# Adaptive layer-norm block: nested short paths, tile conversions on ScalarE, and spreads of K and Q moved in the DMA queue

**Trace summary.** How to read it: one execution, slowest core, us unless ns; L and a number is a source line. 1 busy time by engine, 2 the same in 40 slices (tenths; PEclk the granted TensorE clock), 3 DMA queues, 4 the chain that set the end, 5 groups by cost and what they waited for, 6 DMA issues and landing times.

```text
span 220.5 us, 2782 instructions; the slowest of 8 cores (212.4 to 220.5 us)
## 1 busy us (share of the span) xinstructions
PE 189.1 (86%) x994; PEld 157.8 (72%) x994; DVE 149.1 (68%) x256; ACT 110.7 (50%) x215; POOL 93.8 (43%) x84
## 2 busy tenths in 40 slices
PE   6939699999999469989999498897794899999990
PEld 6839588888887348767866376795793688889970
DVE  2496898977899146799988857889853033333485
ACT  2001978752688565999997265762451022223320
POOL 5169606490338563779979401409920000000021
PEclk9966999999999958999999979999699599999997
DMA  6999999213899970579970000000000000000004
GB/s 77 298 318 314 326 302 273 61 41 86 192 244 176 286 163 0 130 231 303 305 318 0 3 0 3 6 0 3 0 0 9 3 0 0 0 0 3 0 0 190
DMA packets 10899, 25.71 MB, mean 117 GB/s; under 512 B 1280, under 2 KB 1280, under 8 KB 10880
## 3 DMA queue, kind: packets, MB, share of 16 engines
q1 hardware_dynamic: 10880, 25.45, 41.0%
HBM read 20.47 MB, written 1.05 MB: 98 GB/s over the span
## 4 chain that ended last, share of the span: by engine, by line
PE 55%; DVE 19%; DMA 9%; ACT 5%; issue 5%; SPq 3%; POOL 2%; DVEq 0%; ACTq 0%
PE banks L802 17%; PE banks L504 7%; DMA k_lo_own<-k_lo 5%; PE banks L580 5%; PE banks L821 4%; DMA wmod_stage<-wmod 4%; PE banks L827 4%; PE banks L599 3%; PE banks L554 3%; DVE pt_lo L1190 3%; PE banks L540 2%; PE banks L541 2%; PE banks L514 2%; PE banks L649 2%; ACT pt_hi L908 1%
## 5 line engine op out<-in xcount | busy, mean ns | idle before, releaser
L1515 POOL TENSOR_TENSOR pr<-pr,rinv 128x512 f32<-128x512 f32 x30 | 32.1, 1093 | 20.1 <-DVE rinv L1186 19.9
L802 PE MATMUL banks<-h_hi,w_ff 128*128 128x256 f32 (+1 forms) x136 | 28.6, 335 | 5.1 <-issue 3.6
L802 PE MATMUL banks<-h_lo,w_ff 128*128 128x256 f32 (+1 forms) x136 | 28.0, 331 | 2.0 <-DVE h_lo L1402 2.0
L802 PEld LDWEIGHTS banks<-h_hi,w_ff 128*128 128x128 f32 x136 | 22.7, 204 | 8.3 <-issue 6.1
L802 PEld LDWEIGHTS banks<-h_lo,w_ff 128*128 128x128 f32 x136 | 22.4, 205 | 4.1 <-DVE h_lo L1402 2.2
L1445 DVE SCALAR_TENSOR_TENSOR a_sb<-tanh_sb,banks 128x256 f32<-128x256 f32 (+1 forms) x17 | 8.5, 500 | 24.6 <-ACT tanh_sb L1061 23.9
L1605 POOL TENSOR_TENSOR xr<-xr,t 128x512 f32<-128x512 f32 x2 | 2.6, 1334 | 50.3 <-DVE t L1436 50.3
L1190 DVE TENSOR_TENSOR pt_lo<-banks,pt_hi 128x512 fp32r<-128x512 f32 x32 | 20.9, 682 | 4.4 <-ACT pt_hi L908 4.4
L902 ACT ACTIVATE pr<-banks,negmax 128x512 f32<-128x512 f32 x32 | 22.1, 697 | 3.4 <-DVE negmax L1181 3.2
L908 ACT ACTIVATE pt_hi<-banks 128x512 fp32r<-128x512 f32 x32 | 18.8, 608 | 8.7 <-PE banks L554 8.7
L1061 ACT ACTIVATE tanh_sb<-banks,sg_half 128x256 f32<-128x256 f32 (+1 forms) x17 | 9.1, 535 | 24.8 <-PE banks L802 24.7
(11 more groups left out here) (145 smaller groups left out, 412.2 us busy)
## 6 DMA issues: line engine op xcount, KB each, us to landing
w_raw<-w_ffn SPq DMA_DIRECT2D x11, 768.0 KB, 14.0
wmod_stage<-wmod SPq DMA_DIRECT2D x4, 1024.0 KB, 15.8
wmod_stage<-wmod SPq DMA_DIRECT2D x4, 512.0 KB, 9.5
kt<-k_hi SPq DMA_DIRECT2D x12, 128.0 KB, 2.3
xr<-x SPq DMA_DIRECT2D x4, 256.0 KB, 5.6
wq_stage<-w_q SPq DMA_DIRECT2D x2, 512.0 KB, 12.1
wk_stage<-w_k SPq DMA_DIRECT2D x2, 512.0 KB, 14.5
wv_stage<-w_v SPq DMA_DIRECT2D x2, 512.0 KB, 13.8
```

Source lines behind the costliest of these rows:

```text
L802: mm = pe.matmul(bank, lhs, (h2_lo if part == 1 else h2_hi)[:, k, t0:t1], start=(n == 0), stop=(n == KT * parts - 1))
L1515: pool.tensor_tensor(row_, row_, rinv[:, h % 2, st:st + 1].to_broadcast([P, S]), ALU.mult)\
```

**Starting point.**

| what | value |
|---|---|
| median time, 3 runs | 221.46 us |
| time of the profiled execution | 222.29 us |
| its span, slowest core (core 2) | 220.5 us |
| spans of the 8 cores | 212.4 (core 1) to 220.5 us |
| mean granted TensorE clock, core 2 | 0.932 |
| busy: TensorE | 189.1 us (86%) |
| busy: VectorE | 149.1 us (68%) |
| busy: ScalarE | 110.7 us (50%) |
| busy: GpSimd | 93.8 us (43%) |
| look, L947 | 11 instructions, mean 1481 ns |
| zero point, L1546 | 11 instructions, mean 1534 ns |

**Reference program.**

```python
# x: (8, 512, 512); 8 heads of 64; HID = 1408; wq_* are int32 weights
mod = (silu(c) @ wmod).reshape(8, 6, 1, 512)
sa, ca, ga, sb, cb, gb = mod[:, 0] ... mod[:, 5]
ga = (2 * (ga >= 0) - 1) * maximum(abs(ga), 0.25)      # gb likewise
h = layernorm(x) * (1 + ca) + sa
q, k, v = h @ Wq + bq, h @ Wk + bk, h @ Wv + bv        # split into 8 heads
x = x + ga * (softmax(q @ k.T / sqrt(8)) @ v @ Wo + bo)
h = layernorm(x) * (1 + cb) + sb
W(wq, s) = (wq - 128.0) * s[:, None]
x = x + gb * ((silu(h @ W_gate.T) * (h @ W_up.T)) @ W_down.T)
```

**Patch.**

- The loops over the two groups on TensorE and VectorE become a recursion: the test is turned round (`== 0`), the short path stands first, and the second group's test stands inside each branch of the first one. VectorE's last results are in the innermost branches.
- The zero point of tiles 4 to 10 is subtracted by ScalarE, one tile after each of the pieces 4 to 10, and counted by a semaphore of its own; GpSimd keeps tiles 0 to 3.
- In SyncE's queue `spread_k(2)` and `bo_bc` go ahead of FFN tile 0, and `spread_q(3)` ahead of tile 2.
- The looks write to one scratch of their own. Looks 0 and 1 move from head 1 to heads 2 and 3, look 2 from head 3 to head 4, and looks 5 and 6 ahead of the last head's `lower_half`. The waits that guarded the shared scratch are gone.

```diff
 GROUPS = [range(0, EARLY), range(EARLY, MT)]
 FIRST_OF_SECOND = 2 * EARLY
 LO_RING, RAW_RING = 4, 2
-LOOKS_BEFORE_WO = 3
 
 WARM_START, WARM_TURNS, WARM_NORM, WARM_FEATURES = 60, 6, 17, (0, 4, 9, 0)
...
         pt_hi = sb("pt_hi", [P, ST, S], R32)
         pt_lo = sb("pt_lo", [P, ST, S], R32)
         c32 = sb("c32", [D, S])
+        square_out = sb("square_out", [P, 3, F], BF16)
         a32 = sb("a32", [P, 2, S])
         a_hi = sb("a_hi", [P, PAIRS, S], R32)
         a_lo = sb("a_lo", [P, PAIRS, S], R32)
...
         gate_b = over("gate_b", [P, F], F32, place_of["q_lo"])
         bo_bc = over("bo_bc", [P, F], F32, place_of["Wv_lo"] + ffn_tile)
 
-        square_out = [over("square_out0", [P, 3, F], BF16, place_of["Wo_lo"]),
-                      over("square_out1", [P, 3, F], BF16, place_of["q_hi"])]
         ffn_places = ([place_of["Wv_lo"], place_of["h32"], place_of["xn"]]
                       + [place_of["Wq_hi"] + i * ffn_tile for i in range(MT - 3)])
         assert ffn_places[-1] + ffn_tile <= place_of["qt"]
...
         flag_step = sem("flag_step")
         flag_known = sem("flag_known")
         whi_done = sem("whi_done")
+        whi_late_done = sem("whi_late_done")
         raw_loaded = [[sem(f"raw{g}_{i}_loaded") for i in range(RAW_RING)] for g in range(2)]
         wlo_done = [sem(f"wlo{g}_done") for g in range(2)]
         unit_ready = sem("unit_ready")
...
 
             sp.wait_ge(v_ready, ST)
             load_w(3)
+            sp.dma_start(bo_bc[:, :], b_o.partition_broadcast(P)).then_inc(bo_loaded, 16)
+            spread_k(2)
             load_ffn(0)
-            sp.dma_start(bo_bc[:, :], b_o.partition_broadcast(P)).then_inc(bo_loaded, 16)
-
             sp.wait_ge(mod_prod[GB], 1)
             load_ffn(1)
+            spread_q(3)
             sp.wait_ge(mod_prod[CB], 1)
             load_ffn(2)
-            spread_k(2)
-            spread_q(3)
             spread_k(3)
 
             sp.wait_ge(pj_ready, 2 * PAIRS)
...
             def gate_up(i, general):
                 m, t0, t1 = PIECES[i]
                 g, half = group_of(m), t0 // HALF
-                pe.wait_ge(whi_done, m + 1)
+                if g == 0:
+                    pe.wait_ge(whi_done, m + 1)
+                else:
+                    pe.wait_ge(whi_late_done, m - EARLY + 1)
                 if i in (0, EARLY):
 
                     for w in range(2):
...
                         if what == "down" and i < FIRST_OF_SECOND:
                             down_lo(i)
 
-            for g in range(2):
+            def from_group(g):
+
+                if g == 2:
+                    return
                 pe.wait_ge(flag_known, g + 1)
-                with pe.If(pe.value_load(big_flag[0:1, g:g + 1]) != 0):
+                with pe.If(pe.value_load(big_flag[0:1, g:g + 1]) == 0):
+                    feed_forward(g, False)
+                    from_group(g + 1)
+                with pe.Else():
                     feed_forward(g, True)
-                with pe.Else():
-                    feed_forward(g, False)
+                    from_group(g + 1)
                 pe.end_ifs()
+
+            from_group(0)
 
         @block.scalar
         def _(act):
...
             def look(m):
 
                 act.wait_ge(ffn_loaded[m], 16)
-                if m == 0:
-
-                    act.wait_ge(mod_prod[SB], 1)
-                elif m == LOOKS_BEFORE_WO:
-
-                    act.wait_ge(spread[PAIRS - 1][0], SPREAD[0])
-                    act.wait_ge(spread[PAIRS - 1][1], SPREAD[1])
-                else:
+                if m:
 
                     act.wait_ge(looked, m)
-                act.activation(square_out[m >= LOOKS_BEFORE_WO][:, :, :], w_raw[m][:, :, :], ACT.Square,
+                act.activation(square_out[:, :, :], w_raw[m][:, :, :], ACT.Square,
                                accum_out=squares[:, m:m + 1])\
                     .then_inc(looked, 1)
+
+            def zero_point(m):
+
+                act.wait_ge(looked, m + 1)
+                act.activation(w_ff[m][:, :, :], w_raw[m][:, :, :], ACT.Copy, bias=-ZERO_POINT, scale=1.0)\
+                    .then_inc(whi_late_done, 1)
 
 
             act.wait_ge(const_ready, 1)
...
             v_his(3)
 
 
-            LOOK_AT = {1: (0, 1), 3: (2,), 5: (3,), 7: (4,)}
+            LOOK_AT = {2: (0,), 3: (1,), 4: (2,), 5: (3,), 7: (4,)}
             LOOK_PIECES = {EARLY - 1: MT - 2, EARLY: MT - 1}
+            ZERO_PIECES = {EARLY: EARLY, EARLY + 1: EARLY + 1, EARLY + 2: EARLY + 2, EARLY + 3: EARLY + 3,
+                           FIRST_OF_SECOND: EARLY + 4, FIRST_OF_SECOND + 1: EARLY + 5, FIRST_OF_SECOND + 2: EARLY + 6}
             for h in range(H):
                 if h < H - 1:
                     exps(h + 1, 0)
...
                     look(m)
                 if h in FILL:
                     proj_hi(*FILL[h])
+            look(EARLY + 1)
+            look(EARLY + 2)
             lower_half(H - 1)
             result_hi(PAIRS - 1)
...
                         .then_inc(h2_hi_done[0], 1)
 
 
-            look(EARLY + 1)
-            look(EARLY + 2)
             act.wait_ge(gate_mm, 2)
             act.activation(gate_b[:, :], PJ, ACT.Copy).then_inc(gate_done, 1)
             take_x1()
...
                 act.activation(ring(g_hi, i), g32[:, t0:t1], ACT.Copy).then_inc(ghi_done, 1)
                 if i in LOOK_PIECES:
                     look(LOOK_PIECES[i])
+                if i in ZERO_PIECES:
+                    zero_point(ZERO_PIECES[i])
 
         @block.vector
         def _(dve):
...
                 dve.wait_ge(w_hi_done[w], i + 1)
                 if w == 3 and i == 0:
 
-                    dve.wait_ge(looked, LOOKS_BEFORE_WO)
+                    dve.wait_ge(mod_prod[SB], 1)
                 ks = slice(i * KT // 2, (i + 1) * KT // 2)
                 flat = "p k n -> p (k n)"
                 dve.scalar_tensor_tensor(W_lo[w][:, ks, :].rearrange(flat), w_st[w][:, ks, :].rearrange(flat),
...
 
                 n = m - GROUPS[g][0]
                 dve.wait_ge(raw_loaded[g][n % RAW_RING], 16 * (n // RAW_RING + 1))
-                dve.wait_ge(whi_done, m + 1)
+                if g == 0:
+                    dve.wait_ge(whi_done, m + 1)
+                else:
+                    dve.wait_ge(whi_late_done, m - EARLY + 1)
                 if m >= LO_RING:
 
                     dve.wait_ge(d_done, last_piece(m - LO_RING) + 1)
...
                     if i == FIRST_OF_SECOND - 3:
                         group_flag(1)
 
-            for g in range(2):
+            def rest_of_results():
+                for s in range(1, ST):
+                    result(s)
+                    if s >= ST // 2:
+                        dve.wait_ge(y_gated, s + 1)
+                        dve.tensor_tensor(xr[:, s, :], xr[:, s, :], t32[:, s, :], ALU.add).then_inc(y_last, 1)
+
+            def from_group(g):
+
+                if g == 2:
+                    rest_of_results()
+                    return
                 dve.wait_ge(flag_known, g + 1)
-                with dve.If(dve.value_load(big_flag[0:1, g:g + 1]) != 0):
+                with dve.If(dve.value_load(big_flag[0:1, g:g + 1]) == 0):
+                    feed_forward(g, False)
+                    from_group(g + 1)
+                with dve.Else():
                     feed_forward(g, True)
-                with dve.Else():
-                    feed_forward(g, False)
+                    from_group(g + 1)
                 dve.end_ifs()
 
-            for s in range(1, ST):
-                result(s)
-                if s >= ST // 2:
-                    dve.wait_ge(y_gated, s + 1)
-                    dve.tensor_tensor(xr[:, s, :], xr[:, s, :], t32[:, s, :], ALU.add).then_inc(y_last, 1)
+            from_group(0)
 
         @block.gpsimd
         def _(pool):
...
             second_lo(0)
             inv_root(slice(2, 4), 2)
             second_lo(1)
-            for m in GROUPS[1]:
-                zero_point(m)
             for s in range(ST // 2):
 
                 pool.wait_ge(y_gated, s + 1)
```

**After the run.** The kernel now needs 5.5% less time.

The changed kernel takes 209.58 us (median of 4 runs, 208.47 to 210.88) where the kernel before, measured beside it, takes 221.54 us (with a fourth run of 222.89 us behind the three of the table). The ratio is 0.9449, with a 95% interval of 0.9375 to 0.9523. The forecast was 210.0 us in a range of 205.5 to 214.5.

What follows compares the result with a forecast made beforehand. The prediction took TensorE's chain as the bound, with holes rather than arithmetic where the change acts. Its terms, 5 + 2.5 + 4.5 - 1, made 11 us, leaving about 210.5, perhaps one less by clock: 210.0 us, range 205.5 to 214.5.

Steps and rivals of the forecast that it cites:

- attention: Near 74 to 82 us, later looks and spreads ahead of the loads remove TensorE's waits: 4 to 6 us, summed as 5.
- conversions: Half-width FFN pieces: GpSimd's tile conversions moved to ScalarE end TensorE's wait for VectorE's two small subtractions: 2.5 us.
- second branch: Second group's test: short paths end to end remove 2.55 us without issue and some 2 us of low clock: 4.5 us.
- jump at the end: Kernel's end: jumping over the long paths, with VectorE ahead of the last store, costs perhaps 1 us.
- holes of the profile's slowest core: Core 2, 74 to 82 us: TensorE loses 2.94 us, then 2.05, plus about 2 of low clock; 7 us there.
- some 2 us of low clock: After the spread of K holds up the scores: clock at 0.50 of full for four microseconds, about 2 us of work.
- a core with almost no hole there: Core 1, busy 23.4 of 24 us in that stretch, ends at 212.4 against 220.5 us.
- The way to a slower kernel: Code misses at every branch and the end, conversions delaying tanh, clock drops between pieces: near 224 us; chance of slower 0.04.

**Why the prediction's total was right and its terms were not.**

The main cause of the gain is that two kinds of wait of TensorE in the FFN were taken away, and both were on the path of every core: the jumps over the long paths at the two branches, and VectorE's small instructions, slow beside GpSimd's conversions of weight tiles. With the branches of TensorE and VectorE alone put back, the kernel takes 216.13 us instead of 209.58: 6.55 us, what the branches give after the 1.7 us that they cost at the end. With the conversions of tiles 4 to 10 alone put back on GpSimd it takes 214.79 us: 5.2 us. The two make 11.8 of the 12.0 us that were measured; a kernel with both put back was not run, and medians of a few runs differ by up to a microsecond. The prediction came to 11 us with terms of 5 for attention, 2.5 for the conversions, 4.5 for the second branch and minus 1 for a jump at the end.

**The attention term of 4 to 6 us was wrong.** The step that failed was to read the holes of the profile's slowest core, 2.94 and 2.05 us and some 2 us of low clock, as what the slowest core would gain by moving the spreads ahead of the loads in SyncE's queue and the looks (ScalarE's squaring of the weight tiles) to later heads. With the queue and the looks both put back, the kernel takes 209.82 us, which cannot be told from 209.58. There are two reasons. Moving the looks is no gift: where they stood, at head 1, ScalarE now waits 2.40 us for the projection of Q, and where they stand now TensorE waits 1.2 us for ScalarE's exponentials, in three pieces and on every core, which it does on no core with both put back. The stretch from the first product for the gate rows, in head 1, to the first product with Wo is 43.8 to 43.9 us on every core of the changed kernel, against 41.6 us at best before and 40.9 us with both put back. And the two moves need each other. With the queue alone put back the kernel takes 214.37 us, as the spread of K lands late and nothing hides it (a wait of 3.73 us). With the looks alone put back it takes 216.17 us, as ScalarE waits 8.50 us for a tile. Each move pays only against the harm that the other one does; together they trade a spread of 4.3 to 6.0 us between the cores' spans for one of 0.8 to 3.6 us, with the slowest core where it was. What keeps every core at 43.8 us is not shown beyond that 1.2 us, and the core with 48.6 us there before is one of one execution. The prediction had the warning in hand: a core with almost no hole there ended at 212.4 us. It took 4 to 6 us all the same. Its 2 us of low clock also came from the wrong row: at 0.50 of full clock TensorE was busy for only 1.95 us of the four, which costs about 1 us, and the rest lay in the next four microseconds at 0.65. The scratch of the looks was left separate in every run, so what it gave by itself was not measured; the other terms leave nothing for it that is clear of the noise.

**The mechanism of the conversions was right, its size was half.** The prediction counted only the two slow subtractions of `h_lo`, 3.28 us, and took 2.5 us from them. In fact every instruction of VectorE in that stretch that reads and writes SBUF alone was slowed beside GpSimd's conversions: in the run with them back on GpSimd, a CAST pair took 2.22 us for 0.93, a `g_lo` 1.67 for 0.41 and the pair of `h_lo` 3.29 for 0.75, 5.1 us in all. Two `g_lo` rows of 1.69 and 1.71 us stood in the trace before (shown below) and were not read. TensorE waited 4.2 us of the 5.1, and the clock that fell to 0.50 behind the waits cost about 1.5 us more, a term that the sum did not have; that 5.1 is so near the 5.2 of the medians is in part chance. The Trainium skill, page "SBUF — State Buffer", section "Who interferes with whom", says that only the port pair shared by VectorE and GpSimd causes contention and that it is an exclusive lock. The trace agrees: the `g_lo` grew by 1.26 us and the two `h_lo` by 1.27 each, near the 1.56 us of one conversion (7.80 us for five), and those that take an operand from PSUM kept their 0.41 and 0.48 us while GpSimd was still converting. That ScalarE would have room for 1.47 us more per piece was also right: TensorE did not wait for it in the half-width pieces of tiles 0 to 3, and the stretch behind the second flag is 0.6 us longer than with the conversions on GpSimd (45.0 against 44.4 us).

```profile
150.62 1.69 DVE L1458 TENSOR_TENSOR g_lo<-g,g_hi 128x256 fp32r<-128x256 f32 x1
...
156.85 1.71 DVE L1458 TENSOR_TENSOR g_lo<-g,g_hi 128x256 fp32r<-128x256 f32 x1 [0.48 <-ACT g_hi L1074]
```

**The branch was the right mechanism at too small a size, 4.5 us for some 8.2 (6.5 net and the 1.7 that it costs at the end).** The prediction counted the second gap of 2.55 us and 2 us of low clock. It left out the first gap, ahead of the lone matmul (1.55 us in the trace before, labelled as a wait for VectorE), and the 1.0 to 1.3 us ahead of the first FFN product. That they belong to the branch is shown by the run with the branches alone put back: 1.27 us ahead of the first FFN product, and gaps of 3.13 and 2.58 us at the second branch, with all operands there and four packets of instructions in the DMA where the changed kernel has one. The 15 matmuls behind the second gap take 5.55 us, as the granted clock is 0.50 for most of them; the changed kernel runs 16 in 3.70 us. The order of the paths and their nesting share the gain: with the short path first but no nesting the kernel takes 213.6 us. TensorE and VectorE were put back together, so their shares are not told apart. The Trainium skill, page "Runtime: NRT & Kernel Launch", section "Instruction fetch mechanics", says that a taken branch to a target outside the fetched pages has to fetch it by DMA before the engine goes on. The packets beside the gaps agree with it. That the gaps are such fetches is inferred from them; that the order and the nesting of the paths make the gaps is shown. The first gap in the trace before:

```profile
168.94 0.47 PE L802 MATMUL banks<-h_hi,w_ff 128*128 128x512 f32 x1 [1.55 <-DVE g L1448]
```

**The cost at the end was real and a little larger, 1.7 us for 1, but not by the way forecast.** The prediction put it on VectorE, ahead of the last store; VectorE's work there took as long as before, and the stores ended late, as told below. The way to a slower kernel that the prediction named, misses at every branch and conversions that slow the pieces down, did not come: the first full-width matmul follows the second flag by 0.65 us.

So a term too large by some 4.8 us was balanced by two too small, by 2.7 and 3.7 us, less 0.7 for the end: that the total came out was luck. It says little about the reading of the parts.

**What to carry to other kernels.**

Lay the path that is usually taken first, and nest what follows inside it, so that no jump stands between two busy stretches: here that was worth 6.5 us net, of which 4.0 came from the nesting. Before a hole on the slowest core is counted as a gain, look whether the fastest cores have it too; what only some cores had was here the other side of work that was free there. And when GpSimd works in bulk, read the mean of every VectorE line beside it, not only that of the one that TensorE waits for.

**What the runs showed of the hardware that was not expected.**

The end of the kernel grew longer: from the last matmul to the end of the span 5.9 us before, 5.7 with the branches put back, and 7.4 to 8.5 in every kernel with the short path first. The work of VectorE there is the same (the last addition ends 3.3 us after the last matmul's end in both). What differs is the output's DMA. First the kernel before (212 to 222 us, in 40 slices), then the changed one (199 to 208 us):

```profile
GB/s 0 0 0 0 0 0 0 0 0 0 0 0 0 0 106 426 418 99 0 0 0 82 418 426 393 410 336 369 410 295 8 0 0 0 0 0 0 0 0 0
DMA packets 576, 1.05 MB, mean 105 GB/s; under 512 B 64, under 2 KB 64, under 8 KB 576
```

```profile
GB/s 0 73 0 0 0 0 137 410 410 210 0 0 0 0 218 455 346 383 391 364 319 410 364 100 36 46 55 18 27 27 27 18 0 36 0 0 0 0 0 0
DMA packets 580, 1.10 MB, mean 122 GB/s; under 512 B 64, under 2 KB 64, under 8 KB 576
...
q8 instruction: 2, 0.03, 1.7%
q14 instruction: 2, 0.02, 0.6%
```

As the engines leave the short path they jump over the long ones, and four packets of instructions come in, one just ahead of the stores and three among them. The stores then do not end at once: at 18 to 55 GB/s they trickle for some 2 us. The kernel with the short path first but no nesting has two such packets there and stores that trickle at 9 to 26 GB/s (7.9 us to the end); the one with the branches put back has none, and its stores end at once (5.7 us). That the instruction packets made the stores late is an inference from these lines; no run took the jump at the end away by itself.

The releaser that the profile names can be wrong beside a jump: with the branches put back the gap of 3.13 us was put down to a conversion of ScalarE, whose result for that product was there 6.6 us before the gap ended, and in the kernel before the gap of 1.55 us was put down to VectorE, 4.8 us after the second flag was written.
